# Compact skew of the position bias, query quarters, later values and early expert slots in a pre-norm layer with 65,536 gathered experts

### Which function is being tuned?

```
x = x + attn(layernorm(x))     # 16 heads of 64; causal, window of 256
    scores = (q @ k.T + qE[clip(j - i, -64, 64) + 64]) / sqrt(64);  qE = q @ rel_emb.T
x = x + experts(layernorm(x))
    xn = rmsnorm(x, norm_w);  q = xn @ w_q.T          # 8 heads, 2 sides of 128
    s1, i1 = top_k(sim1, 8);  s2, i2 = top_k(sim2, 8) # 256 keys a side
    fs, pk = top_k(s1[:, None] + s2[None, :], 8);  fi = (i1 * 256 + i2)[pk]
    hidden = gelu(xn . expert_down[fi]) * relu(fs)
    out = sum over heads and k of hidden * expert_up[fi]
```

### What does the change do?

A row of the skew is 65 by 16 numbers with the heads innermost; only that part is stored for each tile, and the rest of the DRAM row (128 by 16) is zeroed once. The load fetches the two halves of the partitions apart, each skewed against its own start, and the score step places the bias by three matmuls with the identity, its upper half and its lower half instead of two. Selection scratch gets buffers of its own. The constants have a semaphore each; the norm weights are loaded behind the first skew. In the first tile the values are projected between the first five heads' scores. The expert queries are transposed and scored in quarters. During the first tile's selection up to 10 units are placed in the plan, one behind each step from the first `sel` on.

```
-SKW = 192
+SKW = 128
...
+EARLY = 10
...
-        for j, t in enumerate((2, 0, 1)):
-            a += [("v", t, 0, f"A{2 * j % 4}"), ("v", t, 1, f"A{(2 * j + 1) % 4}")]
...
+        late_v = {0: [(2, 0), (2, 1)], 1: [(0, 0)], 2: [(0, 1)], 3: [(1, 0)], 4: [(1, 1)]} if t == 2 else {}
...
+            for tv, half in late_v.get(h, []):
+                a.append((4, "v", (tv, half), "A3"))
...
-              (3, "tn", 0, "T0"), (4, "fq", 0, "A2"), (4, "fq", 1, "A3"), (4, "fq", 2, "A0"),
-              (3, "ft", 0, "T1"), (4, "fq", 3, "A1")]
-        for h in range(8):
-            if h == 2:
-                a.append((3, "ft", 1, "T0"))
-            a.append((2.5, "sim", h, f"A{(h + 2) % 4}"))
-            for i, (h0, nh) in enumerate(sel_parts(t - 2)):
-                if h == h0 + nh - 1:
-                    a.append((3 + nh / 2, "sel", i, None))
+              (3, "tn", 0, "T0")]
+        rest = ["fq0", "ft0", "fq1", "sim0", "ft1", "fq2", "sim1", "sim2", "ft2", "fq3", "sim3", "ft3",
+                "sim4", "sim5", "sim6", "sim7"]
+        weights = {"fq": 4, "ft": 1.5, "sim": 2.5}
+        nb = 2
+        for x in rest:
+            kind, i = x[:-1], int(x[-1])
+            if kind == "ft":
+                a.append((weights[kind], kind, i, f"T{(i + 1) % 2}"))
+                continue
+            a.append((weights[kind], kind, i, f"A{nb % 4}"))
+            nb += 1
+            for i2, (h0, nh) in enumerate(sel_parts(t - 2)):
+                if kind == "sim" and i == h0 + nh - 1:
+                    a.append((3 + nh / 2, "sel", i2, None))
...
-            put(kind, t, i, bank)
+            if kind == "v" and t == 2:
+                put(kind, i[0], i[1], bank)
+            else:
+                put(kind, t, i, bank)
             w += wt
+
+            if t == 2 and nu < EARLY and (nu or kind == "sel"):
+                unit()
...
-    stg = sb("stg", [128, SKROW], BF16)
+    stg = sb("stg", [128, 65 * NH], BF16)
     skr = sb("skr", [128, SKROW], BF16)
+    eq = sb("eq", [128, 512], BF16)
+    scb = sb("scb", [128, 256], F32)
...
-    eq = skr[:, 2048:2560]
-    scb = skr.bitcast(F32)[:, 1280:1536]
+    identb = ident3[:, 0:128]
...
-        e.dma_start(out=identb[:, :], in_=identd).then_inc(s_const, 16)
+        e.dma_start(out=ident3[:, :], in_=identd).then_inc(s_ident, 16)
         e.dma_start(out=relf[:, :], in_=relTd).then_inc(s_relf, 16)
         for t in range(2):
             e.dma_start(out=xtile(t), in_=xh[128 * t:128 * (t + 1), :]).then_inc(s_x[t], 16)
-        e.dma_start(out=maskb[:, :], in_=maskd).then_inc(s_const, 16)
-        e.dma_start(out=iota8[:, :], in_=iotad).then_inc(s_const, 16)
-        e.dma_start(out=normw[:, :], in_=normwd).then_inc(s_const, 16)
+
+        e.wait_ge(s_stgz, 1)
+        e.dma_start(out=skd.rearrange("(i w) -> i w", w=SKROW)[:, 65 * NH:SKROW],
+                    in_=skr[:, 0:63 * NH]).then_inc(s_skz, 16)
+        e.dma_start(out=maskb[:, :], in_=maskd).then_inc(s_mask, 16)
+        e.dma_start(out=iota8[:, :], in_=iotad).then_inc(s_iota, 16)
...
                 if n == 0:
-                    e.wait_ge(s_stgz, 1)
+                    e.wait_ge(s_skz, 16)
                 else:
-                    e.wait_ge(s_skr, 16 * n)
-                e.dma_start(out=skd.rearrange("(i w) -> i w", w=SKROW), in_=stg[:, :]).then_inc(s_skw, 16)
+                    e.wait_ge(s_skr, 32 * n)
+                e.dma_start(out=skd.rearrange("(i w) -> i w", w=SKROW)[:, 0:65 * NH], in_=stg[:, :]
+                            ).then_inc(s_skw, 16)
                 e.wait_ge(s_skw, 16 * (n + 1))
                 if n:
                     e.wait_ge(s_fi, parts_before(n))
-                e.dma_start(out=skr[:, :],
-                            in_=bass.AP(skd.tensor, 0, [[SKROW - 1, 128], [1, SKROW]])).then_inc(s_skr, 16)
+                for half in range(2):
+                    e.dma_start(out=skr[64 * half:64 * (half + 1), :],
+                                in_=bass.AP(skd.tensor, 64 * half * SKROW, [[SKROW - NH, 64], [1, SKROW]])
+                                ).then_inc(s_skr, 16)
+                if n == 0:
+                    e.dma_start(out=normw[:, :], in_=normwd).then_inc(s_normw, 16)
...
-        e.wait_ge(s_const, 64)
+        e.wait_ge(s_ident, 16)
...
-                        free_after("v", tt, 0)
-                        free_after("v", tt, 1)
-                    e.wait_ge(s_ones, 1)
-                    e.wait_ge(s_skr, 16 * (n + 1))
+                    if t == 2:
+                        e.wait_ge(s_mask, 16)
+                    e.wait_ge(s_skr, 32 * (n + 1))
...
-                adds = [(128 * cur, maskb[:, 128:256])]
+                adds = [(128 * cur, identb, maskb[:, 128:256])]
...
                 else:
-                    adds += [(128 * old, maskb[:, 0:128])]
-                adds += [(128 * mid + 64, skr[:, SKW * i:SKW * i + 64]),
-                         (128 * cur, skr[:, SKW * i + 64:SKW * i + 192])]
-                for j, (o, a) in enumerate(adds):
-                    m = e.matmul(ps[:, o:o + a.shape[1]], identb[:, :], a, start=False,
+                    adds += [(128 * old, identb, maskb[:, 0:128])]
+
+                bias = skr.rearrange("p (c h) -> p c h", h=NH)[:, :, i]
+                adds += [(128 * mid + 64, ident3[:, 128:256], bias[:, 0:64]),
+                         (128 * cur, ident3[:, 128:256], bias[:, 64:128]),
+                         (128 * cur, ident3[:, 256:384], bias)]
+                for j, (o, w, a) in enumerate(adds):
+                    m = e.matmul(ps[:, o:o + a.shape[1]], w, a, start=False,
                                  stop=(j == len(adds) - 1), skip_group_check=True)
                 m.then_inc(s_full[st.bank], 1)
...
             elif kind == "av":
+                if i == 0:
+                    for tt in ((0, 1, 2) if t == 2 else (t,)):
+                        free_after("v", tt, 0)
+                        free_after("v", tt, 1)
+                    e.wait_ge(s_ones, 1)
...
             elif kind == "ft":
-                free_after("fq", t, 2 * i)
-                free_after("fq", t, 2 * i + 1)
-                transposes(st, nat[:, 1024 * i:1024 * (i + 1)])
+                free_after("fq", t, i)
+                take(st)
+                for c in range(4):
+                    o = 512 * i + 128 * c
+                    m = e.transpose(out=PS[st.bank][:, 128 * c:128 * (c + 1)], in_=nat[:, o:o + 128],
+                                    identity=identb)
+                m.then_inc(s_full[st.bank], 1)
             elif kind == "sim":
-                if i == 0:
-                    free_after("ft", t, 0)
-                    if n == 0:
-                        e.wait_ge(s_keys, 16)
-                elif i == 4:
-                    free_after("ft", t, 1)
+                if i % 2 == 0:
+                    free_after("ft", t, i // 2)
+                if i == 0 and n == 0:
+                    e.wait_ge(s_keys, 16)
...
-                if i == 0 and n == 0:
-                    e.wait_ge(s_stgz, 1)
-                e.copy(out=stg.rearrange("p (a c r w) -> p a c r w", c=4, r=2, w=SKW)[:, i // 2, :, i % 2, 0:65],
-                       in_=PS[st.bank][:, 0:260].rearrange("p (h w) -> p h w", w=65)
+                v = stg.rearrange("p (x a c r) -> p x a c r", a=2, c=4, r=2)
+                e.copy(out=v[:, :, i // 2, :, i % 2],
+                       in_=PS[st.bank][:, 0:260].rearrange("p (c x) -> p x c", x=65)
                        ).then_inc(s_free[st.bank], 1)
...
+                    if n == 0:
+                        e.wait_ge(s_normw, 16)
...
                 if t > 2:
-                    b, v = filled["ft", t - 1, 0]
+                    b, v = filled["ft", t - 1, 1]
...
+                if n == 0 and i == 0:
+                    e.wait_ge(s_iota, 16)
...
-    ident = np.eye(128, dtype=ml_dtypes.bfloat16)
+    ident = np.eye(128, dtype=np.float32)
+    upper = np.where(np.arange(128)[:, None] < 64, ident, np.float32(0))
+    ident = np.concatenate([ident, upper, ident - upper], axis=1).astype(ml_dtypes.bfloat16)
```

More of the change, by code:

```diff
@@ L156, in build_core_program @@
     normwd = nc.dram_tensor("normwd", [128, D], F32, kind="ExternalInput").ap()
-    identd = nc.dram_tensor("identd", [128, 128], BF16, kind="ExternalInput").ap()
+    identd = nc.dram_tensor("identd", [128, 3 * 128], BF16, kind="ExternalInput").ap()
     iotad = nc.dram_tensor("iotad", [128, 8], BF16, kind="ExternalInput").ap()
@@ L180, in build_core_program @@
     normw = sb("normw", [128, D], F32)
-    identb = sb("identb", [128, 128], BF16)
+    ident3 = sb("ident3", [128, 3 * 128], BF16)
     iota8 = sb("iota8", [128, 8], BF16)
@@ L231, in build_core_program @@
     s_free = {b: sem("s_free_" + b) for b in PS}
-    s_const = sem("s_const")
+    s_ident, s_mask, s_iota, s_normw = sem("s_ident"), sem("s_mask"), sem("s_iota"), sem("s_normw")
     s_relf = sem("s_relf")
@@ L243, in build_core_program @@
     s_xln = sem("s_xln")
```

(27 more changed lines are left out.)

### Where does the old version spend its time?

The page is one execution under the profiler, slowest core; times in us unless marked ns, Lnnn a source line. Parts: engine busy times, 40 slices in busy tenths (PEclk is TensorE's granted clock), DMA queues, the critical chain, the costliest instruction groups (busy, mean ns, idle before and its releaser), DMA issues.

```text
span 3459.4 us, 30953 instructions; the slowest of 8 cores (3446.8 to 3459.4 us)
## 1 busy us (share of the span) xinstructions
PE 1615.1 (47%) x7920; PEld 699.3 (20%) x7920; DVE 2102.8 (61%) x5175; ACT 762.4 (22%) x1236; POOL 1154.9 (33%) x1035
## 2 busy tenths in 40 slices
PE   5443544634445454553545445443554545445223
PEld 3221221212112121221212212121221212212000
DVE  2567575675746657565675756757565675756644
ACT  3131221313123131321313113131221313123000
POOL 0233333333333333333333333333333333333332
PEclk9666766666667666766666667666766667667556
DMA  9799999999999999999999999999999999999998
GB/s 183 119 175 170 181 169 179 169 168 182 168 180 169 174 176 168 185 169 182 169 167 183 168 181 169 174 179 168 183 169 183 169 168 183 169 180 170 172 169 155
DMA packets 166156, 596.30 MB, mean 172 GB/s; under 512 B 18016, under 2 KB 20192, under 8 KB 165984
## 3 DMA queue, kind: packets, MB, share of 16 engines
q0 software_dynamic: 155760, 550.57, 98.0%
q1 hardware_dynamic: 10224, 43.75, 3.6%
HBM read 1123.78 MB, written 20.97 MB: 331 GB/s over the span
## 4 chain that ended last, share of the span: by engine, by line
DMA 53%; PE 16%; DVE 13%; issue 13%; ACT 3%; POOL 2%; DVEq 0%; POOLq 0%; ACTq 0%
DMA ring<-expt,fi 52%; PE psA L373 7%; PE psU L522 5%; DVE ring L760 3%; DVE diagb L770 2%; POOL ring L347 2%; PE psT L366 1%; ACT tb L550 1%; DMA wqkv<-wqkvT 1%; DVE ti L703 1%; DVE tv L698 1%; DVE pk L723 1%; ACT L542 1%; DVE skr L738 1%; DVE sel L748 1%
## 5 line engine op out<-in xcount | busy, mean ns | idle before, releaser
L760 DVE SCALAR_TENSOR_TENSOR ring<-ring,xnb 128x1024 bf16<-128x1024 bf16 x1024 | 1246.4, 1223 | 1138.6 <-DMA ring<-expt,fi 1136.2
L347 POOL DMA_INDIRECT ring<-expt,fi x1024 | 1148.0, 1121 | 2264.8 <-PE psU L522 2016.0
L522 PE MATMUL psU<-ring,diagb 128*128 128x512 bf16 x2048 | 822.3, 522 | 1189.7 <-DVE diagb L770 1135.9
L522 PEld LDWEIGHTS psU<-ring,diagb 128*128 128x128 bf16 x2048 | 215.7, 121 | 1461.6 <-issue 1405.1
L614 ACT ACTIVATE hg<-hd 128x4 f32<-128x4 f32 x256 | 52.6, 205 | 1697.0 <-DVE ring L760 1696.0
L770 DVE TENSOR_SCALAR diagb<-identb,hg,wall 128x128 bf16<-128x128 bf16 x1024 | 252.2, 317 | 4.5 <-ACT hg L614 4.5
L373 PE MATMUL psA<-wqkv,tb 128*128 128x512 bf16 x768 | 220.4, 440 | 11.6 <-ACT tb L550 9.8
L590 ACT ACTIVATE expb<-psA,nmax 128x384 bf16<-128x384 f32 x256 | 141.5, 580 | 259.1 <-DVE nmax L673 257.9
L434 PE MATMUL psA<-kring,r 64*128 64x384 bf16 x256 | 109.0, 426 | 125.7 <-ACT expb L590 119.4
L366 PE MATMUL psT<-identb,nat 128*128 128x128 bf16 x768 | 71.8, 249 | 196.3 <-DVE nat L664 132.6
L673 DVE TENSOR_REDUCE nmax<-psA 128x1 f32<-128x384 f32 x256 | 135.4, 551 | 39.2 <-PE psA L447 38.5
(11 more groups left out here) (76 smaller groups left out, 1458.3 us busy)
## 6 DMA issues: line engine op xcount, KB each, us to landing
ring<-expt,fi POOLq DMA_INDIRECT x1024, 15.1
skd<-stg SPq DMA_DIRECT2D x16, 768.0 KB, 11.1
skr<-skd SPq DMA_DIRECT2D x16, 768.0 KB, 11.2
xb<-xh SPq DMA_DIRECT2D x18, 512.0 KB, 15.5
out<-xb SPq DMA_DIRECT2D x16, 512.0 KB, 9.8
wqkv<-wqkvT POOLq DMA_DIRECT2D x3, 2048.0 KB, 35.0
wq<-wqT POOLq DMA_DIRECT2D x2, 2048.0 KB, 77.6
wout<-woutT POOLq DMA_DIRECT2D x1, 2048.0 KB, 66.5
```

What stands on the lines that cost most here:

```text
L347: e.indirect_dma_start(out=slot(u), out_offset=None, in_=expt[:, :], in_offset=IndirectOffsetOnAxis(ap=fi32[:, c:c + 1], axis=0),).then_in ...
L522: m = e.matmul(psU[:, 512 * half:512 * (half + 1)], diagb[:, d:d + 128], slot(i)[:, 1024 + 512 * half:1024 + 512 * (half + 1)], start=(s = ...
L760: e.scalar_tensor_tensor(out=dn, in0=dn, scalar=1.0, in1=xnb[:, D * (k % 2):D * (k % 2 + 1)], op0=AO.mult, op1=AO.mult, accum_out=hd[:, c: ...
```

### How fast was the old version?

| | before |
|---|---|
| time, median of 3 runs | 3465.98 us (3463.11 to 3470.2) |
| profiled execution, its own time | 3460.91 us |
| its span, slowest core | 3459.4 us (all cores 3446.8 to 3459.4) |
| busy, share of the span: TensorE / VectorE / ScalarE / GpSimd | 47% / 61% / 22% / 33% |
| mean busy share of the 16 DMA engines, in tenths of 40 slices | 9 7 9 9 ... 9 9 8 |
| gathers: count, us from issue to landing | 1024, 15.1 |
| skew store and skew load: size of each, us to landing | 768.0 KB, 11.1 and 768.0 KB, 11.2 |
| x tile in, out tile: size of each | 512.0 KB, 512.0 KB |

### Did it help?

New time over old: 1.0016, so close to no change.

The changed kernel takes 3468.64 us (median of 14 runs, 3464.81 to 3478.26); the kernel before took 3465.96 us beside it (14 runs). The ratio is 1.0016, 95% interval 1.0009 to 1.0023: 2.7 us slower, where 11 us faster was forecast. The profiled execution has a span of 3464.7 us on its slowest core, against 3459.4.

A forecast was written before the change was run, and what follows sets the result against it. The prediction took the kernel to be bound in steady state by its 16 DMA engines. 38 us less from the compact skew and 27 us more at the start made 11 us faster, 3455 us, range 3422 to 3482.

The forecast's parts named there:

- DMA bytes bound the tiles, and 0.78 MB less per tile gives time: Steady state: the compact skew moves 0.78 MB less, saving 2.5 us per tile, 38 us over 15 tiles.
- Dots ahead of the second list empty the DMA engines: First tile's selection: dots 0 to 7 wait for gathers on VectorE, so the second list comes at about 146, not 127.3.
- The start loses 27 us: Start: tile 3 begins some 30 us late, its key transposes reach about 190; DMA stands idle, 27 us lost.
- The first list comes 5 us earlier, and the longer bias on TensorE stays hidden: First tile: first list at about 113 instead of 118.2 us; the longer bias on TensorE costs no time.
- Query quarters bring the first scores of keys forward by 3 us: First tile: two of the 2.7 us projections leave the path to the first key scores; about 3 us earlier.

### Why was the prediction wrong?

The main cause of the outcome is the placing of ten units in the first tile's selection (the early units), which costs 25 us and so takes back what the compact skew gives: without those units alone the kernel took 3443.37 us against 3468.64. Left to themselves the other parts gain 22 us on the kernel before. The forecast had this loss, but set it against too large a gain and too early a start: 38 us less and 27 more were forecast, 31 less and 35 more were measured on the slowest cores.

- *DMA bytes bound the tiles, and 0.78 MB less per tile gives time.* Right. The skew alone brought 3465.69 us down to 3446.37, and 0.52 MB per tile put back as an unrelated load took away 0.8% of the time. The size was too high, and this term is one of the two that failed: 2.5 us per tile were forecast, 38 us over 15 tiles, by a rate of 308 GB/s worked out from one 40 us window for the skew, an x tile and an out tile together. Measured are 2.2 us on the slowest core (208.2 to 206.0 us between output stores), 31 us over 14 tiles, and 1.8 us in the means of the eight cores, 25 us. Why the skew's bytes were cheaper than that window made them is not shown.

- *Dots ahead of the second list empty the DMA engines.* Right in kind. VectorE takes its steps in order; the second list stood 36.0 us behind the first instead of 9.1, because eight dots, each of which needs its gather, stand ahead of it, and the ninth gather needs the second list. (The Trainium skill, "PSUM — Partial Sum Buffer", section "Engine vs sequencer instructions", says that VectorE's queue is strict FIFO; the trace agrees: the searches for the next lists sat behind dots that waited 7.75, 2.90 and 2.52 us for gathers.) Two more dots wait ahead of the third list, and it came 46.3 us late. With the units allowed only behind the second list the kernel took 3454.28 us, so 14 of the 25 us are the dots ahead of the second list.

- *The start loses 27 us.* Too low: on the slowest core the first output store came 34.9 us late. Of these 24.3 go with the early units, and 10.6 us are left without them. The means of the eight cores have 31.4 late, 27.9 with the early units and 3.5 left; the slowest core without them is one whose third list came late for a reason that is open (last section).

- *The first list comes 5 us earlier, and the longer bias on TensorE stays hidden.* This is the other step that failed, and the one whose mechanism was wrong. The first list came 5.5 us later (3.3 in the means), at 123.7 us instead of the 113 forecast. What follows it went nearly as forecast: 36.0 us to the second list (33 forecast), 25.3 to the third (23), 22.2 to tile 3's key transposes (21). So of the 17 us by which those transposes missed the forecast (207.1 us instead of 190), 10.7 were there at the first list. In steady state the longer bias is indeed hidden (a tile became 2.2 us shorter with it), but the first tile's score stage has nothing else to hide it behind: TensorE is busy there almost without a gap, and the chain that ended last runs through its masks and biases head by head, so that what is added to them reaches the first list, but for what the other parts of the change win back. (This is read from the chains; no run changed the bias matmuls alone.) The forecast itself called TensorE busy there, where it moved the values, but the added bias matmul and its step of 16 elements were not priced. The chain of the kernel before, one head's three masks and two biases and the product that follows:

```profile
77.41 0.36 PE psA L447 x5
77.77 0.26 PE psA L434
```

And the chain of the kernel after, with six:

```profile
77.08 0.74 PE psA L473 x6
77.82 0.26 PE psA L457
```

Both stand at a granted clock of 1.00. 0.38 us more for each of 16 heads is an estimated 6.1 us; the transposes of the attention's output started at 95.1 us instead of 88.4. What moving the values won by itself no run shows: with the skew alone, and the values ahead of all scores, those transposes started at 99.9 us, but at a granted clock of 0.50 from 75 to 100 us, where the changed kernel had 1.00 until 90.

- *Query quarters bring the first scores of keys forward by 3 us.* It was 1.3: from those transposes to the first maximum search 25.2 us became 23.9. The second quarter's projection stands ahead of the first scores on TensorE, and the first two projections took 3.6 and 3.4 us, not 2.7: the granted clock was 0.50 from 110 to 118.5 us, with waits of 1.5 us ahead of the first and 1.1 ahead of the second's transposes, while the three projections in a row of the kernel before had 0.50 at first and 1.00 from 109 us on.

The sum on the slowest cores: 34.9 us lost up to the first output store, 30.9 won in the 14 tiles behind it, 1.3 lost in the last, 5.3 in the profiled spans and 2.7 in the medians. Both terms of the forecast were 7 to 8 us off, and both to the same side, which turned 11 us faster into 2.7 slower. In the means of the eight cores the gain (25) is 13 us below the forecast and the loss (31) 4 above it, so which of the two missed by more is not settled; that both missed the same way is.

What stays open: what the separately awaited constants, the moved values and the query quarters are worth. All the changes but the early units gave 0.9937 of the time before, the compact skew alone 0.9952, and the intervals overlap. In the traces of these two the first list stood at 123.1 and 130.5 us and the first output store at 365.2 and 370.7 us (means of the eight cores), so together they seem to win some 5 us at the start; no run separates them, or the higher granted clock that came with them.

### What carries over to other kernels?

Work that waits for a transfer must not stand, on an engine that runs in order, ahead of the work that starts the next transfers: ten such units cost 25 us here, though each takes 1.2 us. In a kernel bound by DMA a saving of bytes counts in every tile (0.78 MB, 2.2 us on the slowest core), but a start that leaves the DMA engines dry is paid in full. And what is hidden in steady state need not be hidden in the first tile: price added steps there by themselves.

### What did the runs show of the hardware?

The bias matmuls became longer, not only more. The groups by form, kernel before (busy us, mean ns):

```profile
L447 PE MATMUL psA<-skr,identb 128*128 128x128 bf16 x256 | 66.8, 261 | 0.0
L447 PE MATMUL psA<-skr,identb 128*128 128x64 bf16 x256 | 59.1, 231 | 0.0
```

Kernel after:

```profile
L473 PE MATMUL psA<-skr,ident 128*128 128x128 bf16 x256 | 105.4, 412 | 0.0
L473 PE MATMUL psA<-skr,ident 128*128 128x64 bf16 x512 | 104.6, 294 | 0.0
```

With as many columns, but read 16 elements (32 bytes) apart instead of side by side, 128 columns took 412 ns instead of 261 and 64 took 294 instead of 231. The Trainium skill ("SBUF — State Buffer", section "Door 1: The DMA port swizzle") says that an access that crosses into a new 16-byte line pays a penalty, which these rows agree with; no run changed the step alone.

These means mix both levels of the clock. In the first tile's scores, one head's two biases took 0.25 us at a granted clock of 1.00 and 0.37 at 0.50 before the change; the three strided ones took 0.63 us at 1.00 in the changed kernel and 0.65 at 0.50 with the skew alone. So the strided ones hardly gained from the faster clock, while one head's three masks, read side by side, went from 0.50 to 0.34 us.

In the kernel without the early units the third list came 11.3 us behind the second on five cores, as before, but 14.3 to 17.9 on three. On the slowest, VectorE stood still in the middle of a search:

```profile
135.79 0.41 DVE L733 MAX8 tv<-psA 128x8 f32<-128x256 f32 x1
140.79 0.09 DVE L735 MATCH_VALUE_LOAD ti<-tv,psA 128x8 f32 x1 [4.59 <-remote]
```

By its code the step waits for nothing but the maxima ahead of it; the first eleven gathers were under way or being issued then (the last of them at 137.5 us). The kernel before has late third lists on two of its cores (14.0 and 14.3 us). What held VectorE is open.
